# First steps of a pipelined token tower rebuilt: roots, gathers, first residuals, constants and set-up in other places

### What is the reference?

```python
def tok(turns, poly, pos, gamma, beta, ids):
    x = turns[ids]
    powers = x[..., None] ** jnp.arange(5)
    emb = jnp.einsum('bstp,tpd->bsd', powers, poly) + pos[:s][None]
    mu, var = mean(emb), mean(square(emb - mu))
    return (emb - mu) * rsqrt(var + 1e-12) * gamma + beta
def attn(x, W1, W2, Wp, bp, norm_w, l1, l2):
    # q1,k1,v1 from W1, q2,k2 from W2; 12 heads of 16
    a1, a2 = softmax(q1 @ k1.T * scale), softmax(q2 @ k2.T * scale)
    o = (a1 - (l1 - l2 + 0.1) * a2) @ v1
    return (o * rsqrt(mean(o * o) + 1e-6) * norm_w) @ Wp + bp
def ffn(x, Wg, bg, W1, b1, W2, b2):
    top = argmax(x @ Wg + bg)
    return gelu(x @ W1[top] + b1[top]) @ W2[top] + b2[top]
h = tok(...)
h = h + attn(layernorm(h), ...)
h = h + ffn(layernorm(h), ...)
```

### What does the change do?

Six things are done to the first steps.

- `roots` is not called in steps -4 and -3. In steps -2 to 2 it takes the variance of the first norm alone: k = 1 of the two variances, no variance of the output norm, and a power of 2 columns in place of 6. From step 3 on it is as before. `roots_at` and `vars_at` count the semaphores accordingly.
- The gather of group g is issued five steps ahead of the group's own number instead of four; step -4 issues those of groups 0 and 1 one after another.
- For groups 0, 1 and 2 the residual h0 and `hb` are made on DVE, in slot 8 of steps -3, -2 and -1, with three operations, in place of three on POOL.
- ScalarE issues the loads of the constants (14 transfers) ahead of its first step and no longer in slot 4 of step -3.
- The three fills of `Ks_all` with the columns of ones of `Vx` and `Vl`, and the small constants that depend on no load, are written by DVE in step -4 (before: in steps -2, -1 and 0, and in step 1).
- The rest of the set-up block of step 1 (the scaled projection weights, the gate's weights and bias, `b1T`, the zeroing of `o_bank`) is cut in eight pieces behind slots of steps 0, 1 and 2, through `prepare_between`. The transpose that feeds `b1T` moves from step 1 to step 0, and the waits for the set-up move to where its results are read.

The diff, cut to its core (what is left out replaces counts by `roots_at` and `vars_at` in waits of ScalarE and VectorE):

```diff
-             "gather": (2, 4), "H0": (8, 3), "PW": (10, 4), "X3L": (4, -4)}
+             "gather": (2, 5), "H0": (8, 3), "PW": (10, 4), "X3L": (4, -4)}
...
+ROOTS, ALL_ROOTS = FIRST + 2, 3
+H0_DVE = 3
...
+def roots_at(step):
+    return max(0, step - ROOTS + 1)
+def vars_at(step):
+    return roots_at(step) + max(0, step - ALL_ROOTS + 1)
...
-                n = at.const - FIRST + 1
+                n = roots_at(at.const)
...
-                pool.tensor_scalar(var[:, 0:2, :], mvs[:, :, :, 1], 1.0, 1e-5, ALU.mult, ALU.add).then_inc(S["var_set"], 1)
+                every = at.const >= ALL_ROOTS
+                k = 2 if every else 1
+                pool.tensor_scalar(var[:, 0:k, :], mvs[:, 0:k, :, 1], 1.0, 1e-5, ALU.mult, ALU.add).then_inc(S["var_set"], 1)
                 pool.tensor_scalar(nb2[:, 0, :], mvs[:, 0, :, 0], -1.0, 0.0, ALU.mult, ALU.add).then_inc(S["nb2_set"], 1)
-                ge(pool, S["sq_set"], upto(at.const - 2, GB))
-                pool.tensor_scalar(var[:, 2, :], sumsq[:, :], 1.0 / D, 1e-6, ALU.mult, ALU.add).then_inc(S["var_set"], 1)
-                pool.wait_ge(S["var_set"], 2 * n)
-                pool.tensor_tensor(rs[:, :, :], var[:, :, :], mhalf[:, :, :], ALU.pow).then_inc(S["rs_set"], 1)
+                if every:
+                    ge(pool, S["sq_set"], upto(at.const - 2, GB))
+                    pool.tensor_scalar(var[:, 2, :], sumsq[:, :], 1.0 / D, 1e-6, ALU.mult, ALU.add).then_inc(S["var_set"], 1)
+                pool.wait_ge(S["var_set"], vars_at(at.const))
+                n_ = 3 if every else 1
+                pool.tensor_tensor(rs[:, 0:n_, :], var[:, 0:n_, :], mhalf[:, 0:n_, :], ALU.pow).then_inc(S["rs_set"], 1)
...
+            def gather(g):
+                ge(pool, S["pw_ready"], g - 2)
+                for b in range(GB):
+                    pool.indirect_dma_start(
+                        out=turn[:, g % 3, b, :], out_offset=None, in_=turns,
+                        in_offset=bass.IndirectOffsetOnAxis(ap=ids[:, GB * g + b:GB * g + b + 1], axis=0))\
+                        .then_inc(turns_in[g % 3], 16)
...
-                if slot == 0:
+                if slot == 0 and at.const >= ROOTS:
...
+                if (at.const, slot) == (FIRST, 0):
+                    gather(0)
                 if due("gather"):
-                    off = POOL_PLAN["gather"][1]
-                    c = at.par(off)
-                    ge(pool, S["pw_ready"], at.val(off, 1, -2))
-                    for b in range(GB):
-                        pool.indirect_dma_start(
-                            out=turn[:, c, b, :], out_offset=None, in_=turns,
-                            in_offset=bass.IndirectOffsetOnAxis(ap=ids[:, at.val(off, GB, b):at.val(off, GB, b) + 1], axis=0))\
-                            .then_inc(turns_in[c], 16)
-                if due("H0"):
+                    gather(at.const + POOL_PLAN["gather"][1])
+                if due("H0") and at.const + POOL_PLAN["H0"][1] >= H0_DVE:
...
+                    if at.const + off == 0:
+                        pe.wait_ge(S["setup_dve"], 1)
...
-                if at.it is None and at.const == 1:
+                if at.const == 0:
...
-                        pe.wait_ge(S["setup_dve"], 1)
+                        pe.wait_ge(S["w_scaled"], 8)
...
-                    if at.it is None and (at.const, slot) == (FIRST + 1, 4):
-                        load_constants()
...
+            load_constants()
...
+                if at.const == FIRST:
+                    for c in range(3):
+                        V.memset(Ks[c].rearrange("p t n -> p (t n)").bitcast(I32), ONES16).then_inc(S["ones_set"], 1)
+                        V.memset(Vx[c][:, :, :, HD:HD + 1], 1.0).then_inc(S["w_scaled"], 1)
+                        V.memset(Vl[c][:, :, :, HD:HD + 1], 1.0).then_inc(S["vl_ones"], 1)
+                    V.memset(bg16[:, :], 0.0).then_inc(S["bg_split"], 1)
+                    dve.wait_ge(S["setup_pool"], 15)
+                    for r in range(0, 96, 32):
+                        V.memset(one_row[r:r + 1, :], 1.0).then_inc(S["one_set"], 1)
+                    V.tensor_copy(ekey[:, :], ekey_i[:, :]).then_inc(S["w_scaled"], 1)
+                    V.tensor_scalar(taken[0][:, 0, :], base_i[:, :], 1.0 / P, None, ALU.mult).then_inc(S["taken_set"], 1)
+                    V.tensor_copy(first_row[:, :], base_i[:, :]).then_inc(S["w_scaled"], 1)
+                    V.tensor_copy(steps_f[:, :], steps_i[:, :]).then_inc(S["w_scaled"], 1)
...
-                if FIRST + 2 <= at.const < FIRST + 5:
-                    c = at.const - FIRST - 2
-                    V.memset(Ks[c].rearrange("p t n -> p (t n)").bitcast(I32), ONES16).then_inc(S["ones_set"], 1)
-                    V.memset(Vx[c][:, :, :, HD:HD + 1], 1.0).then_inc(S["w_scaled"], 1)
-                    V.memset(Vl[c][:, :, :, HD:HD + 1], 1.0).then_inc(S["vl_ones"], 1)
-                if at.const == 1:
+            def prepare_between(at, slot):
+                if (at.const, slot) == (0, 2):
                     dve.wait_ge(S["b1_ready"], 1)
                     V.tensor_copy(b1T[:, :], o_bank[:, 0:EXPERTS * HT]).then_inc(S["w_scaled"], 1)
-                    dve.wait_ge(S["w_scaled"], 4)
+                    dve.wait_ge(S["w_scaled"], 7)
                     V.memset(o_bank[:, :], 0.0).then_inc(S["w_scaled"], 1)
+                if (at.const, slot) == (0, 6):
...
-                    dve.wait_ge(S["w_scaled"], 8)
+                if (at.const, slot) == (1, 0):
+                    dve.wait_ge(S["w_scaled"], 11)
+                    V.tensor_copy(wp[:, :, 0, :], wpst[:, :, :]).then_inc(S["w_scaled"], 1)
                     V.tensor_tensor(wgs[:, :, 1, :], wgst[:, :, :], wgs[:, :, 0, :], ALU.subtract)\
                         .then_inc(S["w_scaled"], 1)
-                    V.tensor_copy(wp[:, :, 0, :], wpst[:, :, :]).then_inc(S["w_scaled"], 1)
-                    dve.wait_ge(S["setup_pool"], 15)
-                    V.tensor_copy(ekey[:, :], ekey_i[:, :]).then_inc(S["w_scaled"], 1)
-                    V.tensor_scalar(taken[0][:, 0, :], base_i[:, :], 1.0 / P, None, ALU.mult).then_inc(S["taken_set"], 1)
                     V.tensor_copy(bg_part[:, :], bgate[:, :]).then_inc(S["bg_split"], 1)
-                    V.memset(bg16[:, :], 0.0).then_inc(S["bg_split"], 1)
-                    for r in range(0, 96, 32):
-                        V.memset(one_row[r:r + 1, :], 1.0).then_inc(S["one_set"], 1)
+                if (at.const, slot) == (1, 4):
+                    dve.wait_ge(S["bg_split"], 2)
                     dve.wait_ge(S["one_set"], 3)
-                    dve.wait_ge(S["bg_split"], 2)
                     V.tensor_copy(bg16[0:32, :], bg_part[0:32, :]).then_inc(S["bg_split"], 1)
                     V.tensor_tensor(bg_rest[:, 0, :], bgate[:, :], bg_part[:, :], ALU.subtract).then_inc(S["bg_split"], 1)
+                    dve.wait_ge(S["w_scaled"], 13)
+                    V.tensor_tensor(wp[:, :, 1, :], wpst[:, :, :], wp[:, :, 0, :], ALU.subtract)\
+                        .then_inc(S["w_scaled"], 1)
+                if (at.const, slot) == (1, 8):
                     dve.wait_ge(S["bg_split"], 4)
                     V.tensor_copy(bg_part[:, :], bg_rest[:, 0, :]).then_inc(S["bg_split"], 1)
+                if (at.const, slot) == (2, 0):
...
+                if (at.const, slot) == (2, 4):
                     dve.wait_ge(S["bg_split"], 7)
-                    V.tensor_copy(bg16[64:96, :], bg_rest[64:96, 1, :]).then_inc(S["bg_split"], 1)
-                    dve.wait_ge(S["bg_split"], 8)
-                    V.tensor_copy(first_row[:, :], base_i[:, :]).then_inc(S["w_scaled"], 1)
-                    V.tensor_copy(steps_f[:, :], steps_i[:, :]).then_inc(S["w_scaled"], 1)
-                    dve.wait_ge(S["w_scaled"], 13)
-                    V.tensor_tensor(wp[:, :, 1, :], wpst[:, :, :], wp[:, :, 0, :], ALU.subtract)\
-                        .then_inc(S["setup_dve"], 1)
+                    dve.wait_ge(S["w_scaled"], 14)
+                    V.tensor_copy(bg16[64:96, :], bg_rest[64:96, 1, :]).then_inc(S["setup_dve"], 1)
...
+                    prepare_between(at, slot)
...
+                if slot == 8 and 0 <= at.const + 3 < H0_DVE:
+                    off = 3
+                    ge(dve, S["rs1_set"], at.val(off, 1, 1))
+                    ge(dve, S["e1_set"], at.val(off, GB, GB))
+                    ge(dve, S["xn_set"], at.val(off, GB, 0))
+                    ge(dve, S["xh_set"], at.val(off, GB, 0))
+                    for b, done in ((0, "gm_set"), (1, "h0_set")):
+                        V.scalar_tensor_tensor(out=h0[:, b, :], in0=e1[:, b, :], scalar=rs1[:, 1, b:b + 1],
+                                               in1=beta[:, :], op0=ALU.mult, op1=ALU.add).then_inc(S[done], 1)
+                    ge(dve, S["gm_set"], at.val(off, 1, 1))
+                    ge(dve, S["h0_set"], at.val(off, 1, 1))
```

(13 more changed lines are left out.)

### What did one profiled run look like?

The page is one execution under the profiler, slowest core; times in us unless marked ns, Lnnn a source line. Parts: engine busy times, 40 slices in busy tenths (PEclk is TensorE's granted clock), DMA queues, the critical chain, the costliest instruction groups (busy, mean ns, idle before and its releaser), DMA issues.

```text
span 964.4 us, 35148 instructions
## 1 busy us (share of the span) xinstructions
PE 811.9 (84%) x11931; PEld 635.0 (66%) x11932; DVE 748.8 (78%) x2085; ACT 629.9 (65%) x1409; POOL 578.3 (60%) x974
## 2 busy tenths in 40 slices
PE   1658899998999999999998999845179999999994
PEld 0446667776767777777776777633168787788884
DVE  1677899999999999999999999744556666666663
ACT  0336788888888888888888888756244444445451
POOL 7875777887787788788788775335502322323232
PEclk9968999999999999999999999886579999999998
DMA  3274556765665765665665665472232222323220
GB/s 82 63 123 103 116 102 142 145 119 133 147 127 125 141 140 121 147 139 124 132 140 113 143 150 129 101 194 91 111 98 82 92 85 77 99 75 97 80 80 6
DMA packets 157315, 108.82 MB, mean 113 GB/s; under 512 B 17652, under 2 KB 146790, under 8 KB 157174
## 3 DMA queue, kind: packets, MB, share of 16 engines
q1 hardware_dynamic: 141554, 79.94, 37.0%
q0 software_dynamic: 9504, 19.68, 7.5%
q10 hardware_dynamic: 6116, 7.36, 2.7%
HBM read 59.91 MB, written 47.20 MB: 111 GB/s over the span
## 4 chain that ended last, share of the span: by engine, by line
PE 47%; DVE 17%; issue 11%; DMA 8%; ACT 6%; POOL 6%; SPq 3%; ACTq 0%; DVEq 0%; POOLq 0%
PE s_bank L863 6%; PE t_bank L863 6%; PE misc L722 6%; DMA Qs_all<-nmT 6%; PE o_bank L875 6%; PE misc L875 6%; DVE nm L1191 5%; PE misc L678 3%; DVE qkl L1317 3%; PE o_bank L825 3%; PE misc L686 3%; PE s_bank L785 3%; PE misc L738 2%; PE t_bank L798 2%; DVE bst L1156 1%
## 5 line engine op out<-in xcount | busy, mean ns | idle before, releaser
L945 ACT ACTIVATE probs<-t_bank 128x512 f32<-128x512 f32 x384 | 227.8, 597 | 95.9 <-PE t_bank L798 90.9
L1191 DVE TENSOR_REDUCE nm<-s_bank 128x4 f16<-128x512 f32 x384 | 253.4, 677 | 30.4 <-PE s_bank L785 29.6
L632 POOL DMA_INDIRECT out_dram<-xn,tokens x70 | 72.8, 1041 | 187.3 <-DVE xn L1438 176.0
L722 PE MATMUL misc<-xT,wqkv 128*128 128x256 f16 x960 | 128.6, 284 | 22.0 <-DVE o L1292 15.5
L722 PEld LDWEIGHTS misc<-xT,wqkv 128*128 128x128 f16 x960 | 92.0, 101 | 45.4 <-DVE o L1292 18.1
L567 POOL DMA_INDIRECT routed<-row,slot_i x64 | 64.0, 1000 | 65.4 <-DVE slot_i L1310 53.1
L785 PE MATMUL s_bank<-Ks_all,Qs_all 48*128 48x128 f16 x1536 | 78.2, 222 | 20.7 <-DVE nm L1191 20.6
L798 PE MATMUL t_bank<-Qs_all,Ks_all 49*128 49x128 f16 x1536 | 76.8, 220 | 17.8 <-DMA Qs_all<-nmT 13.4
L1420 DVE CAST Qs_all<-probs 128x512 f16<-128x512 f32 x105 | 47.1, 449 | 49.2 <-ACT probs L1059 49.2
L886 ACT ACTIVATE xT<-misc 128x768 f16<-128x768 f16 x50 | 41.9, 838 | 66.4 <-PE misc L678 66.4
L785 PEld LDWEIGHTS s_bank<-Ks_all,Qs_all 48*128 48x128 f16 x1536 | 44.4, 95 | 54.0 <-DVE nm L1191 34.4
(11 more groups left out here) (188 smaller groups left out, 1994.2 us busy)
## 6 DMA issues: line engine op xcount, KB each, us to landing
Qs_all<-qk_dram SPq DMA_DIRECT2D x192, 96.0 KB
Ks_all<-qk_dram SPq DMA_DIRECT2D x192, 96.0 KB
row<-routed SPq DMA_DIRECT2D x35, 400.0 KB, 3.2
qk_dram<-qkh SPq DMA_DIRECT2D x32, 256.0 KB
qk_dram<-qkl SPq DMA_DIRECT2D x32, 256.0 KB
qk_dram<-qkh SPq DMA_DIRECT2D x32, 128.0 KB, 1.9
qk_dram<-qkl SPq DMA_DIRECT2D x32, 128.0 KB, 2.2
hb<-in_L_ffn_W_dram ACTq DMA_DIRECT2D x1, 2304.0 KB, 22.2
```

The costliest lines, as they stand in the source:

```text
L632: pool.indirect_dma_start(out=out.rearrange("b s d -> (b s) d"), out_offset=bass.IndirectOffsetOnAxis(ap=tokens[:, c, j:j + 1], axis=0), i ...
L722: mm = pe.matmul(m[:, half * GT:half * GT + GT], wqkv[:, r, part, t * P:t * P + P], xT[:, k, :], start=i == 0, stop=i == len(TERMS) - 1)
L945: nc.scalar.activation(probs[k % PROBS][:, :], t_bank[k % 2][:, :], ACT.Exp, scale=SCALE)\
L1191: V.tensor_reduce(nm[at.par(off)][:, b, k % 2, 4 * (cc // 2):4 * (cc // 2) + 4], s_bank[k % 2][:, :].rearrange("n (i m) -> n i m", i=4), A ...
```

### What were the times without the change?

| what | before |
|---|---|
| time, median of 3 runs | 964.22 us (964.1 to 965.77) |
| the profiled execution | 966.11 us |
| its span in the profile | 964.4 us |
| busy: PE (matmul) | 811.9 us, 84% |
| busy: DVE (VectorE) | 748.8 us, 78% |
| busy: ACT (ScalarE) | 629.9 us, 65% |
| busy: POOL (GpSimd) | 578.3 us, 60% |
| granted TensorE clock, mean | 0.948 |

### What did the forecast say?

Filling steps were taken as paced by latency chains across GpSimd, ScalarE, TensorE and VectorE, later steps by VectorE. Savings of 2.5, 5.5, 2.5, 2, 3 and 0.5 us sum to 16 us, so 948 us, range 941 to 956.

### Faster or slower?

Change in run time: -0.99%.

The changed kernel took 957.73 us (median of 8 runs, 952.67 to 961.53) against 965.64 us for the kernel before in the same session (8 runs, 964.1 to 970.47). The ratio is 0.9901, with a 95% interval of 0.9874 to 0.9928. In a later session, with other runs of before beside it, it took 959.31 us against 965.67 us, ratio 0.9925 (0.990 to 0.995). It is faster, by 6 to 8 us in medians, about half of what was forecast (16 us), and the time lies above the range of 941 to 956 us. Single executions spread over 9 us, so times are read here together with dates in the traces. The profiled execution took 961.32 us, near the slow end.

A forecast was written before the change was run, and what follows sets the result against it.

The forecast's parts named there:

- the sum: All estimated savings in the first steps added up: 16 us, so 948 us.
- the first gather: Head of the kernel: roots of constants from 4.33 to 6.86 us stand before it; removing them saves 2.5 us.
- the residual: First three groups: GpSimd's three operations move to VectorE (0.75 us for two such blocks); 1.8 us each, 5.5 us.
- two fills: Fill of Ks_all (1.34 us on the chain) and its repetition a step later, moved into idle VectorE time: 2 of 2.7 us.
- the early constants: New cost: ScalarE issues fourteen transfers before its first step, beside the weights; thought to fit into idle time.
- the filling passes its savings on: First six or so of 41 steps: time saved in the fill should reach the end nearly one for one.
- the round trip of Q and K: Part of the not-faster case: it paces steps 0 to 2 regardless; 964 to 966 us; within 0.2% 0.03, slower 0.02.
- two terms: Roots: 2.5 us removed ahead of the first gather, and 2.5 us from calls cut to two columns.
- the narrow calls: Roots cut from six columns (1.66 us) to two, without third variance: 0.9 us in each of about three steps, 2.5 us.
- The set-up block of step 1: Starts at 63.36 us, holds TensorE's next scores back by 5.46 us; moving some to the start, spreading the rest: 3 us.
- Gathers a step ahead: Gathers issued one step earlier add perhaps 0.5 us.

### Why the direction was right and the size twice too large

The forecast was 948 us, 16 us gained, in a range of 941 to 956; the kernel took 957.73 us, ratio 0.9901 (0.9874 to 0.9928), and 959.31 us in a second session. The main cause of the gain is a shorter filling of the pipeline: the powers of group 8, the first ones in the steady part, are copied 6.3 and 8.2 us sooner in two traces, and the medians fell by 7.9 and 6.4 us. The step that failed is the sum. It took what an operation costs on its engine for what its removal gains, step after step, without asking what else the next operation waits for: 2.5 us for the first gather, which came 1.5 us later instead, 5.5 us for the residual, worth 0.9 to 2.8 us, 2 us for two fills, the first worth 0.2 us, and the early constants at nothing, which cost 2.4 us.

**That the filling passes its savings on was right.** Two root calls left out of the kernel before put everything 1.5 us ahead at the first norm and 1.8 us at group 8. The constants' loads, moved back to where they were, gave 2.4 us at the first gather and at the norm and 2.3 us at group 8. The fear that the round trip of Q and K swallows whatever comes before it did not come true: it delays, but by a fixed amount for all that reaches it through group 0.

**Most of the lead appears in step 1.** At the powers of group 4 (64.0 us before) the changed kernel was 1.4 and 2.8 us ahead in its two traces, at those of group 5 (88.8 us before) 6.4 and 8.4 us. The set-up block stood between them.

**The first gather was counted at 2.5 us gained and came 1.5 us later.** It was issued at 5.35 us in place of 7.50 us, but the powers started at 14.24 us in place of 12.79 us. The sum took the issue for the arrival. Two things stood between them. First, the weights' transfers, by all that the traces show: with the root calls alone left out of the kernel before, the issue 2.2 us sooner brought the rows 0.9 us sooner, and GpSimd waited 4.11 us for them. Second, the constants, asked for at once: they keep the DMA engines at shares of 1.22 and 0.86 from 10 to 14 us. With the first gather issued at 5.35 us in both, the rows were taken up at 11.89 us with the constants late (in the kernel before without the two root calls) and at 14.24 us with the constants early. With their loads back in step -3 the changed kernel had its rows 2.4 us sooner and took 955.14 us beside 959.31 us; the intervals of these totals overlap. The forecast had said that these fourteen transfers fit into idle time. ScalarE's time was idle; the DMA engines were not. The Trainium skill ("DMA: Bandwidth & Descriptors", section "Issuing engines are not separate DMA queues") says that transfers started by the scalar, sync and GpSimd engines run on the same 16 DMA engines and interleave. The traces agree: with ScalarE's loads ahead of it GpSimd's gather, issued at 5.35 us in both, had its rows taken up 2.35 us later.

**The roots were counted at 5.0 us in two terms, and came short of it.** These were 2.5 us for the calls ahead of the first gather and 2.5 us for the narrow calls, 0.9 in each of three steps. With all calls back at full width in the changed kernel the first rows came 1.4 us later and the first norm 3.3 us later, 1.9 us of it from the calls of steps -3 and -2; group 8 came 1.2 and 3.2 us later. That kernel took 962.35 us, ratio 0.9957 (0.9932 to 0.9983). It is the largest part that was isolated.

**The residual on VectorE was counted three times, and up to the first scores it counted once.** The sum had 1.8 us for each of three groups, 5.5 us. Undone for all three, the norm of group 0 came 1.2 us later, the first scores 1.4 us later than in the second trace of the changed kernel (no later than in the first), and group 8 0.9 to 2.8 us later. In the changed kernel GpSimd is on the chain of waits only until the norm of group 0. From there it runs through the products, the copies, the issues of the stacking transfers and 5.13 us of waiting for K, to the first scores at 53.23 us. In step -1 the last product of the roots was ready at 34.43 us in place of 38.70 us, 4.3 us sooner, but the low halves of the normed rows, GpSimd's next work, which need its result, started only 0.9 us sooner (40.88 for 41.79), and 2.2 us sooner in the second trace (39.59), because ScalarE makes the second normed block behind its copies of Q and K. The timeline of the changed kernel shows the wait:

```profile
34.23 0.20 POOL L541 TENSOR_TENSOR nb<-nb,rs 128x2 f32<-128x2 f32 x1
...
36.30 0.54 ACT L1035 ACTIVATE xn<-h,nb,rs 128x192 f32<-128x192 f32 x1
...
39.27 0.60 ACT L906 ACTIVATE qkh<-misc 128x512 f16<-128x512 f32 x1 [2.00 <-PE misc L740]
39.76 0.54 ACT L1035 ACTIVATE xn<-h,nb,rs 128x192 f32<-128x192 f32 x1
...
40.88 0.42 POOL L555 TENSOR_TENSOR xs<-xn,xs 128x128 f16<-128x128 f32 x1 [3.65 <-ACT xs L1035]
```

**The fills of `Ks_all` were counted at 2 us for two; the first was worth 0.2 us.** The chain of waits of before charged 1.34 us to it, from 36.83 us. But what follows it also needed ScalarE's copy of Q and K, and that ended at 37.97 us, just 0.2 us before the fill at 38.17 us:

```profile
36.83 1.34 DVE L1098 MEMSET Ks_all<- 128x1536 int32 x1 [0.27 <-issue]
...
37.37 0.60 ACT L886 ACTIVATE qkh<-misc 128x512 f16<-128x512 f32 x1 [1.53 <-PE misc L722]
...
38.15 0.66 DVE L1317 TENSOR_TENSOR qkl<-misc,qkh 128x512 f16<-128x512 f32 x1
```

In the changed kernel the lead before and after this place is the same within 0.14 us (1.84 and 1.98 us). The next fill was in the way for longer: in the trace of before ScalarE's copy had ended at 48.88 us and the fill ended at 50.00 us, so it held VectorE for up to 1.1 us:

```profile
48.28 0.60 ACT L886 ACTIVATE qkh<-misc 128x512 f16<-128x512 f32 x1 [0.89 <-PE misc L722]
...
48.66 1.34 DVE L1098 MEMSET Ks_all<- 128x1536 int32 x1 [0.27 <-issue]
...
49.98 0.66 DVE L1317 TENSOR_TENSOR qkl<-misc,qkh 128x512 f16<-128x512 f32 x1
```

That is read from one trace; neither fill was put back by itself.

**The set-up block of step 1 was counted at 3 us; that was right at the place, and half of it was given back.** By the diff it is spread in seven pieces over steps 0 to 2, and not in eight. With the block in one piece again TensorE waited 4.26 us for it; VectorE's maxima of the scores behind it came 3.1 us later, group 5 2.7 us, group 8 1.5 us later, and the total was no higher (958.10 beside 959.31 us). Spreading moves VectorE's work and removes none, and VectorE's idle time gets less as the pipeline fills: in the changed kernel it was busy for 18.50 of the 24 us from 60 us on and for 21.74 of the 24 us from 96 us on. That this is what takes the rest back was read from the trace and not tested by itself. With the block in one piece the lead still grew by 2.3 us between groups 4 and 5. About 1.2 us of this stands already at the maxima behind the block, which is 3.4 us long for 4.8 in that kernel, since 1.3 us of it stay in step -4; the rest was not isolated.

Gathers a step ahead were counted at 0.5 us and not tried alone.

### What carries over to other kernels?

At the start of a kernel, a transfer issued sooner may be there hardly any sooner when the DMA engines are full (0.94 us of issue were worth 0.1 us here): look at the DMA share and the GB/s between issue and use, and load what is needed late after what is needed first, whoever issues it. The price of an operation on the chain of waits can be far above its worth (1.34 us for 0.2 us here); look up when the other input of its follower ends. A saving on one engine counts in the steps where that engine is waited for last, so it has to be read off step by step, and multiplied only then.

### What did the runs show of the hardware?

Up to 34 us two executions of the changed kernel agree within 0.1 us; then the same ten matmuls took 1.26 us in one and 2.32 us in the other. The durations point to the two levels of TensorE's clock, 2.4 and 1.2 GHz: later in the first trace ten such matmuls took 1.27 us at 48.99 us, with a granted clock of 1.00, and 2.31 us at 63.80 us, with a granted clock of 0.50. But the profile gives a granted clock of 1.00 in both stretches (36 to 38 us), as from the start of the trace to 43 us, so the durations of the rows have to be read there:

```profile
36.92 2.32 PE L740 MATMUL misc<-xT,wqkv 128*128 128x256 f16 x10 [0.99 <-DVE qkl L1343]
```

and in the second trace of the same kernel:

```profile
36.68 1.26 PE L740 MATMUL misc<-xT,wqkv 128*128 128x256 f16 x10 [1.20 <-DVE qkl L1343]
```

The Trainium skill ("TensorE: Matmul & The Clock Gate", Part 1) warns that the clock's trace events have been seen to be unreliable and should be cross-checked; by the durations this trace bears it out in this stretch. For a change worth 8 us it means that a single pair of traces can be off by about 2 us at the end of the filling (the two traces of the changed kernel were 2.0 us apart at group 5), and that variants have to be compared with a copy of the changed kernel from the same session.
